# Quads of four batches in a gated attention block: skip and keys in 64x64 tiles, x loaded in two layouts

## The chip, the cores and the metric

The kernel runs on one core of a Trainium2 chip. Its time is the device time of one execution in microseconds (us). A core has TensorE (PE in the profile; PEld is its weight loading), VectorE (DVE), ScalarE (ACT), GpSimd (POOL) and SyncE (SP), each with a queue of instructions that it takes in order. They wait for each other by semaphores. SBUF is the working memory of 128 partitions; TensorE writes to eight PSUM banks.

## The reference

x is (32, 64, 512) in float32, the context (32, 64, 128). For each of the 32 batches, with C = 64 channels, N = 512 and M = 128:

```python
def _L0_xattn_ref(pcd_up, pcd_down, Wq, Wk, Wv, Wskip):
    q = jnp.einsum('oc,bcn->bon', Wq, pcd_up)
    k = jnp.einsum('oc,bcm->bom', Wk, pcd_down)
    v = jnp.einsum('oc,bcm->bom', Wv, pcd_down)
    energy = jnp.einsum('bcn,bcm->bnm', q, k) / scale        # scale = sqrt(64)
    attention = jax.nn.softmax(energy, axis=-1)
    x = jnp.einsum('bnm,bcm->bcn', attention, v)
    skip = jnp.einsum('oc,bcn->bon', Wskip, pcd_up)
    return skip + x
...
x = x + jnp.tanh(g_xattn[0]) * _L0_xattn_ref(_layernorm(x), ctx, Wq, Wk, Wv, Wskip)
x = x + jnp.tanh(g_ffn[0]) * (scale * (_layernorm(x) @ (2 * kernel - 1)))     # kernel: 512 x 512 of 0 and 1
```

## The kernel before

Two batches of 64 channels fill the 128 partitions and make a pair; there are 16 pairs (t = 0 to 15). Wq and Wk are multiplied into one 64x64 matrix once (`score_w`), so that the keys are this matrix times the context, and the scores are the normalized x (`up`) times the keys. `score_w`, `skip_w` and `value_w` are 128x128 matrices with the 64x64 weight twice on the diagonal, so one full matmul serves both batches of a pair. tanh of the first gate is multiplied into `skip_w` and `value_w`.

For a pair the work goes around the engines like this:

- VectorE measures x (`measure_x`, L455), makes the small statistics (`statistics`, L461), GpSimd raises the variance to the power -1/2 (`rstd_of`, L610), and VectorE writes `up` (`normalize`, L478).
- TensorE makes the scores (`scores`, L234): 8 matmuls of 64 rows, in turn for the one batch (upper half of the array) and the other (lower half), each half with its PSUM bank. The probabilities come with 512 rows of n and 128 columns of m for each batch.
- VectorE takes the maxima (`maxima`, L483), one instruction for each batch b. ScalarE takes the exponentials with sums (`exponentials`, L380, four instructions for each b), VectorE the reciprocals (`invert`, L488), GpSimd multiplies by them (`divide`, L615).
- TensorE turns the probabilities (`turn_probs`, L251), ScalarE copies them out (`copy_probs`, L388), TensorE makes the values times them (`values`, L260: two matmuls of 128 rows, one in the left columns for the first batch, one in the right for the second) onto the bank where `skip` (L243, one full matmul of 512 columns) had started the sum.
- VectorE adds x (`residual`, L492) and measures the result x1 (`measure_x1`, L459); GpSimd normalizes it (`normalize_x1`, L624). ScalarE rounds it to 16 bits (`head`, L395), and GpSimd takes what is left (`rest`, L632). Both parts are transposed by DMA (`turn`, SyncE).
- TensorE multiplies both by the signs (`ffn`, L272, 4 + 4 matmuls), VectorE adds x1 (`result`, L498), SyncE stores.

Every engine's order is written out by hand. In the steady loop TensorE does for t = 4 to 15:

```python
                scores(t)
                values(t - 2)
...
                ffn(t - 4)
                turn_probs(t - 1, 0)
                turn_probs(t - 1, 1)
                skip(t)
```

The eight PSUM banks are two for scores, two for turned probabilities, two for attention sums, two for sign products (in the start also for keys and values). There is one set of score banks, so `scores(t)` waits until both exponentials of pair t - 1 are done. The tail turns x1 of the last two pairs on TensorE (`turn_x1`) instead of by DMA.

In the start SyncE issues x in 16 loads of 256 KB and the signs (256 KB) as the fourth. ScalarE issues the weights and the context (pair 0, then 1 to 3, then the rest), and GpSimd the three gate scalars, spread over all partitions. `keep_warm` is a run of matmuls on zeros.

Of the kernel before, what the change touches and what calls it, by code (L numbers as in the profile page):

```python
# [8 lines left out]
ALU = mybir.AluOpType  # L9
# [6 lines left out]
def flamingo_gated_block(nc, x, ctx, g_xattn, g_ffn, Wq, Wk, Wv, Wskip, signs, scale, out):  # L16
    B, C, N = x.shape
    M = ctx.shape[2]
    PAIRS = B * C // P
    NT = N // P  # L20
    LAST = PAIRS - 1
    AHEAD = 4
# [3 lines left out]
    x_pairs = x.rearrange("(t b) c n -> (b c) t n", b=2)  # L26
    ctx_pairs = ctx.rearrange("(t b) c m -> (b c) t m", b=2)
    out_pairs = out.rearrange("(t b) c n -> (b c) t n", b=2)
    halves = [slice(0, C), slice(C, 2 * C)]

    KEY_GROUPS = [(0, 1), (1, 4), (4, 8), (8, 12), (12, 16)]
    VALUE_GROUPS = [(0, 4), (4, 8), (8, 12), (12, 16)]

    with ExitStack() as stack:
# [11 lines left out]
        minus_half = sbuf("minus_half", [P, 2])  # L46
# [4 lines left out]
        gates = sbuf("gates", [P, 4])  # L51
        tanh_gates = sbuf("tanh_gates", [P, 2])
        ffn_gain = sbuf("ffn_gain", [P, 1])
        signs_raw = sbuf("signs_raw", [P, NT, N], U8)
        signs_sb = sbuf("signs_sb", [P, NT, N], F16)
        score_w = sbuf("score_w", [P, P])
        skip_w = sbuf("skip_w", [P, P])
        value_w = sbuf("value_w", [P, P])


        x_all = sbuf("x_all", [P, PAIRS, N])
        x1 = sbuf("x1", [P, PAIRS, N])
        up = sbuf("up", [P, PAIRS, N])
        ctx_in = sbuf("ctx_in", [P, PAIRS, M])
        keys = sbuf("keys", [P, PAIRS, M])
# [3 lines left out]
        inv_sums = sbuf("inv_sums", [P, PAIRS, 2, NT])  # L69

        ROUNDS = PAIRS + AHEAD
        moments = sbuf("moments", [P, ROUNDS, 2, 6])
        mean_var = sbuf("mean_var", [P, ROUNDS, 2, 2])
        var_eps = sbuf("var_eps", [P, ROUNDS, 2])
        minus_mean = sbuf("minus_mean", [P, ROUNDS, 2])
        rstd = sbuf("rstd", [P, ROUNDS, 2])


        probs = sbuf("probs", [P, 2, 2, NT, M])
# [7 lines left out]
        ps_scores = [bank(f"ps_scores{b}", [P, NT, M]) for b in range(2)]  # L87
        ps_probs_t = [bank(f"ps_probs_t{b}", [P, N]) for b in range(2)]
        ps_attn = [bank(f"ps_attn{k}", [P, N]) for k in range(2)]
        ps_ffn = [bank(f"ps_ffn{k}", [P, N]) for k in range(2)]  # L90

        ps_values, ps_keys = ps_ffn
        late_turned = {LAST - 1 + b: ps_probs_t[b][:, :].rearrange("p (k m) -> p k m", k=NT) for b in range(2)}
        setup_banks = [ps_attn[0][:, 0:P], ps_probs_t[0][:, 0:C], ps_probs_t[1][:, 0:C]]
        last_halves = [(slice(0, N // 2), ps_ffn[1]), (slice(N // 2, N), ps_attn[0])]

        x_loaded = [sem(f"x_loaded{t}") for t in range(PAIRS)]
        ctx_loaded = [sem(f"ctx_loaded{k}") for k in range(3)]
# [10 lines left out]
        ident_ready = sem("ident_ready")  # L109
        tanh_ready = sem("tanh_ready")  # L110
        gain_ready = sem("gain_ready")
        signs_ready = sem("signs_ready")
        w_products = sem("w_products")
# [3 lines left out]
        first_keys_ready = sem("first_keys_ready")  # L117
        keys_ready = sem("keys_ready")
# [3 lines left out]
        x1_measured = sem("x1_measured")  # L122
        aggregated = sem("aggregated")
        stats_ready = sem("stats_ready")
        rstd_ready = sem("rstd_ready")
        up_ready = sem("up_ready")
        scores_made = sem("scores_made")
# [20 lines left out]
        def ctx_part(t):  # L148
            return 0 if t == 0 else 1 if t < 4 else 2

        def measured(g):
            return slice(0 if g < PAIRS else 1, 2 if g >= AHEAD else 1)

        @block.sync
        def _(sp):
            def load_x(t):
                sp.dma_start(x_all[:, t, :], x_pairs[:, t, :]).then_inc(x_loaded[t], 16)

            def turn(t):
                par = t % 2  # L160

                if t >= 2:
                    sp.wait_ge(ffn_made, t - 1)
                sp.wait_ge(hi_ready, t + 1)
                sp.dma_start_transpose(turned_hi[:, par, :, :], flat_hi[:, par, :]).then_inc(hi_landed[par], 16)
                sp.wait_ge(lo_ready, t + 1)
                sp.dma_start_transpose(turned_lo[:, par, :, :], flat_lo[:, par, :]).then_inc(lo_landed[par], 16)

            def store(t):
                sp.wait_ge(out_ready, t + 1)  # L170
                sp.dma_start(out_pairs[:, t, :], x_all[:, t, :]).then_inc(stored, 16)
# [5 lines left out]
            for t in range(3, PAIRS):  # L177
                load_x(t)
            for t in range(2):
                turn(t)  # L180
            for t in range(2, LAST - 1):
                store(t - 2)
                turn(t)
            for t in range(LAST - 3, LAST):
                store(t)
            for k, (cols, _) in enumerate(last_halves):
                sp.wait_ge(out_ready, LAST + 1 + k)
                sp.dma_start(out_pairs[:, LAST, cols], x_all[:, LAST, cols]).then_inc(stored, 16)
            sp.wait_ge(stored, 16 * (PAIRS + 1))

        @block.tensor
        def _(pe):
            def keep_warm(count):
                for _ in range(count):
                    pe.matmul(ps_ffn[0][:, 0:P], zeros[:, :], zeros[:, :], start=True, stop=True)

            def make_keys(k):
                first, end = KEY_GROUPS[k]
                pe.wait_ge(ctx_loaded[ctx_part(first)], 16)
                if k == 0:  # L200
                    pe.wait_ge(w_ready, 1)
                elif k == 1:
                    pe.wait_ge(first_keys_ready, 1)
                else:
                    pe.wait_ge(keys_ready, k - 1)
                pe.matmul(ps_keys[:, 0:(end - first) * M], score_w[:, :],
                          ctx_in[:, first:end, :].rearrange("p t m -> p (t m)"),
                          start=True, stop=True).then_inc(keys_made, 1)

            def make_values(k, held):  # L210
                first, end = VALUE_GROUPS[k]
                pe.wait_ge(ctx_loaded[ctx_part(end - 1)], 16)
                if k == 0:
                    pe.wait_ge(w_ready, 2)
                else:
                    pe.wait_ge(vals_ready, k)
                if k == 3:

                    pe.wait_ge(keys_ready, len(KEY_GROUPS) - 1)
                for i, t in enumerate(range(first, end)):  # L220
                    mm = pe.matmul(held[:, i * P:(i + 1) * P], ctx_in[:, t, :], value_w[:, :], start=True, stop=True)
                mm.then_inc(vals_made, 1)

            def scores(t):
                pe.wait_ge(up_ready, t + 1)
                if t == 0:
                    pe.wait_ge(first_keys_ready, 1)
                else:
                    pe.wait_ge(keys_ready, t // 4 + 1)

                    pe.wait_ge(exp_ready, 2 * t)
                for j in range(NT):
                    for b, half in enumerate(halves):
                        mm = pe.matmul(ps_scores[b][:, j, :], up[half, t, j * P:(j + 1) * P], keys[half, t, :],  # L234
                                       start=True, stop=True)
                mm.then_inc(scores_made, 1)

            def skip(t):
                if t == 0:
                    pe.wait_ge(w_ready, 3)  # L240
                if t >= 2:
                    pe.wait_ge(x1_ready, t - 1)
                pe.matmul(ps_attn[t % 2][:, :], skip_w[:, :], up[:, t, :], start=True, stop=False,  # L243
                          skip_group_check=True)

            def turn_probs(t, b):
                pe.wait_ge(probs_ready, 2 * t + b + 1)
                if t >= 1:
                    pe.wait_ge(probs_t_ready[b], t)
                for j in range(NT):  # L250
                    mm = pe.transpose(ps_probs_t[b][:, j * P:(j + 1) * P], probs[:, t % 2, b, j, :], ident[:, :])  # L251
                mm.then_inc(probs_turned, 1)

            def values(t):
                if t % 4 == 0:
                    pe.wait_ge(vals_ready, t // 4 + 1)
                pe.wait_ge(probs_t_ready[0], t + 1)
                pe.wait_ge(probs_t_ready[1], t + 1)
                for b, half in enumerate(halves):
                    mm = pe.matmul(ps_attn[t % 2][half, :], vals[:, t, half], probs_t[:, t % 2, b, :],  # L260
                                   start=False, stop=True, skip_group_check=True)
                mm.then_inc(attn_made, 1)

            def ffn_part(t, part, sums_to, cols=slice(0, N)):
# [421 lines left out]
```

## Time and profile before

| | |
|---|---|
| median of three timed runs | 125.72 us (124.93 to 126.73) |
| profiled execution, its time | 125.11 us |
| span of its instructions | 123.0 us |
| mean granted TensorE clock | 0.958 |
| TensorE, VectorE, GpSimd, ScalarE busy | 108.9, 90.1, 80.8, 72.8 us |
| read from HBM, written | 5.60 MB, 4.19 MB |

The span runs from the first to the last instruction; some 2.1 us of the time lie around it. Busy shares are means over the start, the steady loop and the tail, which have different limits. Matmuls are pipelined, so what one costs is read from start to next start and not from its duration.

### The profile page before, as it was taken

To read this page: it belongs to the slowest core of one execution; us is meant where nothing else is said; L and a number is where in the kernel's file an instruction comes from. 1 tells how busy PE (TensorE), PEld (TensorE's weight loads), DVE (VectorE), ACT (ScalarE), POOL (GpSimd) and SP (SyncE) were. 2 spreads that over 40 slices of the span, in tenths; PEclk is the share of its full clock that TensorE was granted. 3 is DMA by queue.
4 is the path that set the end of the run, shared out by engine and by line. 5 is a ranking of instruction groups with operands and counts; after the bars stand their busy time and mean duration, and the time that the engine had idled before them with its cause. 6 is when DMAs were issued, how large, how long until landed. Compare 5 with 4: busy or idle time off the path is not lost. (4 is left out here: it accounts for less than half of the span.)

```text
span 123.0 us, 2300 instructions
## 1 busy us (share of the span) xinstructions
PE 108.9 (89%) x696; PEld 63.3 (51%) x696; DVE 90.1 (73%) x236; ACT 72.8 (59%) x307; POOL 80.8 (66%) x94
## 2 busy tenths in 40 slices
PE   6423797699997999999999999999999999999991
PEld 6313675365464555645546455546464646443560
DVE  1360359957979798888897979797978876847962
ACT  0041026296685959675959595959595958981110
POOL 6312101981797978777979788797979798896100
PEclk9975569999999999999999999999999999999999
DMA  4859995000022224243342433425242425444134
GB/s 103 182 181 381 400 385 183 12 0 5 0 42 43 43 43 133 43 133 87 79 125 58 126 62 109 80 91 91 88 85 85 88 87 89 128 128 85 51 120 171
DMA packets 23163, 13.61 MB, mean 111 GB/s; under 512 B 16368, under 2 KB 19184, under 8 KB 23152
## 3 DMA queue, kind: packets, MB, share of 16 engines
q1 hardware_dynamic: 20512, 12.33, 35.4%
q10 hardware_dynamic: 2544, 1.15, 3.3%
q8 instruction: 5, 0.08, 0.3%
q14 instruction: 6, 0.05, 0.1%
q0 software_dynamic: 96, 0.00, 0.1%
HBM read 5.60 MB, written 4.19 MB: 80 GB/s over the span
## 5 line engine op out<-in xcount | busy, mean ns | idle before, releaser
L380 ACT ACTIVATE probs<-ps_scores,minus_max 128x128 f32<-128x128 f32 x128 | 44.8, 374 | 10.8 <-DVE minus_max L483 10.7
L615 POOL TENSOR_TENSOR probs<-probs,inv_sums 128x512 f32<-128x512 f32 x32 | 33.9, 1061 | 6.8 <-DVE inv_sums L488 6.8
L610 POOL TENSOR_TENSOR rstd<-var_eps,minus_half 128x2 f32<-128x2 f32 (+1 forms) x20 | 12.7, 636 | 22.8 <-DVE var_eps L473 22.8
L380 ACT ACTIVATION_READ_ACCUMULATOR probs<-ps_scores,minus_max 128x1 f32 x128 | 27.5, 215 | 0.0
L483 DVE TENSOR_REDUCE minus_max<-ps_scores 128x4 f32<-128x512 f32 x32 | 20.5, 682 | 4.9 <-PE ps_scores L234 4.9
L234 PEld LDWEIGHTS ps_scores<-keys,up 64*128 64x128 f32 x256 | 16.6, 196 | 14.3 <-issue 12.1
L234 PE MATMUL ps_scores<-keys,up 64*128 64x128 f32 x256 | 19.5, 294 | 2.4 <-ACT probs L380 2.4
L395 ACT ACTIVATE flat_hi<-x_normed 128x512 f16<-128x512 f32 x14 | 8.8, 630 | 17.9 <-POOL x_normed L624 17.9
L388 ACT ACTIVATE probs_t<-ps_probs_t 128x512 f32<-128x512 f32 x32 | 17.9, 631 | 0.9 <-PE ps_probs_t L251 0.9
L251 PEld LDWEIGHTS ps_probs_t<-ident,probs 128*128 128x128 f32 x128 | 14.9, 141 | 4.7 <-POOL probs L615 1.3
L260 PE MATMUL ps_attn<-probs_t,vals 128*64 128x512 f32 x64 | 17.3, 618 | 0.0
L251 PE MATMUL ps_probs_t<-ident,probs 128*128 128x128 f32 x128 | 17.0, 274 | 0.2
L243 PE MATMUL ps_attn<-up,skip_w 128*128 128x512 f32 x32 | 16.5, 596 | 0.0
L632 POOL TENSOR_TENSOR flat_lo<-x_normed,flat_hi 128x512 f16<-128x512 f32 x14 | 16.1, 1153 | 0.0
L272 PE MATMUL ps_ffn<-signs_sb,turned_hi 128*128 128x512 f16 (+1 forms) x64 | 16.1, 374 | 0.0
L272 PE MATMUL ps_ffn<-signs_sb,turned_lo 128*128 128x512 f16 (+1 forms) x64 | 16.0, 373 | 0.0
L624 POOL TENSOR_SCALAR x_normed<-x,minus_mean,rstd 128x512 f32<-128x512 f32 x15 | 14.2, 944 | 1.6
L488 DVE RECIPROCAL inv_sums<-sums 128x4 f32<-128x4 f32 x32 | 5.6, 174 | 10.5 <-ACT probs L380 10.5
L492 DVE TENSOR_TENSOR x<-ps_attn,x_all 128x512 f32<-128x512 f32 x16 | 10.9, 681 | 2.3 <-PE ps_attn L260 2.3
L455 DVE BATCH_NORM_STATS2 moments<-x_all 128x6 f32<-128x512 f32 x16 | 10.9, 679 | 2.0 <-DMA x_all<-in_x 2.0
L272 PEld LDWEIGHTS ps_ffn<-signs_sb,turned_hi 128*128 128x128 f16 x64 | 5.4, 98 | 12.5 <-issue 8.7
L498 DVE SCALAR_TENSOR_TENSOR x_all<-ps_ffn,ffn_gain,x 128x512 f32<-128x512 f32 x15 | 10.9, 726 | 0.4 <-PE ps_ffn L272 0.4
(56 smaller groups left out, 96.6 us busy)
## 6 DMA issues: line engine op xcount, KB each, us to landing
x_all<-in_x SPq DMA_DIRECT2D x16, 256.0 KB, 9.0
out<-x_all SPq DMA_DIRECT2D x15, 256.0 KB, 2.0
ctx_in<-in_ctx ACTq DMA_DIRECT2D x1, 768.0 KB, 11.0
signs_raw<-in_L_ffn_kernel SPq DMA_DIRECT2D x1, 256.0 KB, 9.5
out<-x_all SPq DMA_DIRECT2D x2, 128.0 KB, 1.7
turned_hi<-flat_hi SPq DMA_TRANSPOSE x14, 2.4
turned_lo<-flat_lo SPq DMA_TRANSPOSE x14, 2.4
ctx_in<-in_ctx ACTq DMA_DIRECT2D x1, 192.0 KB, 11.7
```

What stands on the lines that cost most here:

```text
L234: mm = pe.matmul(ps_scores[b][:, j, :], up[half, t, j * P:(j + 1) * P], keys[half, t, :], start=True, stop=True)
L243: pe.matmul(ps_attn[t % 2][:, :], skip_w[:, :], up[:, t, :], start=True, stop=False, skip_group_check=True)
L251: mm = pe.transpose(ps_probs_t[b][:, j * P:(j + 1) * P], probs[:, t % 2, b, j, :], ident[:, :])
L260: mm = pe.matmul(ps_attn[t % 2][half, :], vals[:, t, half], probs_t[:, t % 2, b, :], start=False, stop=True, skip_group_check=True)
L272: mm = pe.matmul(sums_to[:, cols], turned[:, t % 2, k, :], signs_sb[:, k, cols], start=part == 0 and k == 0, stop=part == 1 and k == NT - 1)
L380: last = nc.scalar.activation(probs[:, t % 2, b, j, :], ps_scores[b][:, j, :], ACT.Exp, bias=minus_max[:, t, b, j:j + 1], accum_out=sums[: ...
L388: nc.scalar.activation(probs_t[:, t % 2, b, :], ps_probs_t[b][:, :], ACT.Copy).then_inc(probs_t_ready[b], 1)
L483: nc.vector.tensor_reduce(minus_max[:, t, b, :], ps_scores[b][:, :, :], AX_X, ALU.max, negate=True).then_inc(max_ready, 1)
L610: nc.gpsimd.tensor_tensor(rstd[:, g, cols], var_eps[:, g, cols], minus_half[:, cols], ALU.pow).then_inc(rstd_ready, 1)
L615: nc.gpsimd.tensor_tensor(probs[:, t % 2, b, :, :], probs[:, t % 2, b, :, :], inv_sums[:, t, b, :, None].broadcast_to([P, NT, M]), ALU.mul ...
L624: nc.gpsimd.tensor_scalar(x1_normed[:, t % 2, :], x1[:, t, :], minus_mean[:, t + AHEAD, 1:2], rstd[:, t + AHEAD, 1:2], ALU.add, ALU.mult). ...
L632: nc.gpsimd.tensor_tensor(flat_lo[:, t % 2, :], x1_normed[:, t % 2, :], flat_hi[:, t % 2, :], ALU.subtract).then_inc(lo_ready, 1)
```

## The change

Four batches 4q to 4q + 3 make a quad (q = 0 to 7). x is loaded twice. The first copy goes straight to `up`, is measured there and normalized in place; its pair t = 2q + p has batches 4q + p and 4q + 2 + p in its partition halves. The second copy (`x_all`, 512 KB for each quad) has batches 4q, 4q + 1 and 4q + 2, 4q + 3 together; the residual and the results use it. So the one row half of `up` holds the two batches of the one result, the other row half those of the other, and the skip of a quad is four matmuls of 64x64, each in its own quarter of the array. The same goes for the keys. `score_w` and `skip_w` are no longer diagonal; they have the 64x64 weight once in each row half. Scores have two sets of banks; the turned probabilities share banks with attention sums, sign products and, at the end, scores. The loop runs over quads, with the scores of two pairs together and the values of two results together. VectorE takes one reciprocal for each pair, and the small statistics of x1 (two results) and x (two pairs) are made once for a quad, with one power on GpSimd, from quad 4 on; x of the first eight pairs has its own statistics. GpSimd normalizes x of pairs 2 to 5. The gates are loaded as one row of three numbers and spread by a matmul with a row of ones; ScalarE and not VectorE scales the value and skip weights. Context and gates are issued by SyncE. Stores are of 512 KB; the last ones are halved between the queues of SyncE and ScalarE.

The loop of TensorE and the new skip, keys and values:

```diff
+                for s in range(2):
+                    for p, rows in enumerate(halves):
+                        mm = pe.matmul(ps_keys[p][halves[s], 0:(end - first) * M], score_w[rows, :],
+                                       ctx_in[rows, 2 * first + s:2 * end:2, :],
+                                       start=True, stop=True, skip_group_check=True)
...
             def scores(t):
-                    pe.wait_ge(exp_ready, 2 * t)
+                if t >= 2:
+                    pe.wait_ge(exp_ready, 2 * t - 2)
...
-                pe.matmul(ps_attn[t % 2][:, :], skip_w[:, :], up[:, t, :], start=True, stop=False,
-                          skip_group_check=True)
+                for p in range(2):
+                    for r, rows in enumerate(halves):
+                        pe.matmul(ps_attn[r][halves[p], :], skip_w[rows, :], up[rows, 2 * q + p, :],
+                                  start=True, stop=False, skip_group_check=True)
...
+                for p, half in enumerate(halves):
+                    mm = pe.matmul(ps_attn[r][half, :], vals[:, u, half], probs_t[:, p, r, :],
                                    start=False, stop=True, skip_group_check=True)
...
+            for q in range(4, QUADS - 1):
+                v, f = q - 2, q - 3
+                scores(2 * q)
+                scores(2 * q + 1)
+                skip(v)
+                values(2 * v)
+                values(2 * v + 1)
+                turn_probs(2 * q - 2, 0)
+                ffn(2 * f, 0)
+                turn_probs(2 * q - 2, 1)
+                turn_probs(2 * q - 1, 0)
+                ffn(2 * f + 1, 0)
+                ffn(2 * f, 1)
+                ffn(2 * f + 1, 1)
+                turn_probs(2 * q - 1, 1)
```

The loops of ScalarE, VectorE and GpSimd:

```diff
+            for q in range(4, QUADS - 1):
+                exponentials(2 * q, 0)
+                exponentials(2 * q, 1)
+                copy_probs(2 * q - 2, 0)
+                exponentials(2 * q + 1, 0)
+                copy_probs(2 * q - 1, 0)
+                copy_probs(2 * q - 2, 1)
+                exponentials(2 * q + 1, 1)
+                head(2 * q - 4)
+                copy_probs(2 * q - 1, 1)
+                head(2 * q - 3)
...
+            for q in range(4, QUADS):
+                v, f = q - 2, q - 3
+                result(2 * f - 1)
+                for b in range(2):
+                    maxima(2 * q, b)
+                for b in range(2):
+                    maxima(2 * q + 1, b)
+                residual(2 * v)
+                residual(2 * v + 1)
+                measure_x1(2 * v)
+                invert(2 * q)
+                measure_x1(2 * v + 1)
+                statistics(q)
+                if 2 * q + 4 < PAIRS:
+                    measure_x(2 * q + 4)
+                    measure_x(2 * q + 5)
+                if 2 * q + 2 < PAIRS:
+                    normalize(2 * q + 2)
+                    normalize(2 * q + 3)
+                result(2 * f)
+                invert(2 * q + 1)
...
+            for q in range(4, QUADS - 1):
+                v = q - 2
+                divide(2 * q, 0)
+                rstd_of(q, q - 1, round_columns(q))
+                normalize_x1(2 * v)
+                normalize_x1(2 * v + 1)
+                rest(2 * v)
+                rest(2 * v + 1)
+                divide(2 * q, 1)
+                divide(2 * q + 1, 0)
+                divide(2 * q + 1, 1)
```

The start on TensorE, ScalarE and SyncE, and TensorE's end:

```diff
+            load_x(0)
+            for k, scalar in enumerate((g_xattn, g_ffn, scale)):
+                sp.dma_start(gates[:, k:k + 1], scalar[None, :]).then_inc(gates_loaded, 16)
+            load_ctx(0)
             load_x(1)
             load_x(2)
+            load_ctx(1)
+            load_x(3)
+            load_ctx(2)
+            load_x(7)
+            load_x(4)
+            load_residual(0)
+            load_x(5)
+            sp.wait_ge(x_loaded[7], 16)
             sp.dma_start(signs_raw[:, :, :], signs.rearrange("(k p) f -> p k f", p=P)).then_inc(signs_loaded, 16)
...
             scores(0)
+            mm.then_inc(w_turned_made, 1)
+            pe.wait_ge(gates_loaded, 48)
+            pe.wait_ge(consts_set, 2)
+            pe.matmul(gates_spread, ones_row[:, :], gates[:, 0:3], start=True, stop=True).then_inc(gates_made, 1)
+
             make_keys(1)
             scores(1)
+            make_values(0)
             make_keys(2)
+            scores(2)
+            make_values(1)
+            make_values(2)
+            make_values(3)
+            scores(3)
...
+            copy_keys(0, 0)
+            act.wait_ge(gates_made, 1)
+            nc.scalar.activation(tanh_gates[:, :], gates_spread[:, 0:2], ACT.Tanh).then_inc(tanh_ready, 1)
+            nc.scalar.activation(ffn_scale[:, :], gates_spread[:, 2:3], ACT.Copy).then_inc(scale_ready, 1)
...
+            last.then_inc(w_ready, 1)
+            nc.scalar.activation(skip_w[:, :], w_turned[1], ACT.Identity,
+                                 scale=tanh_gates[:, 0:1]).then_inc(w_ready, 1)
             exponentials(0, 0)
+            copy_keys(1, 0)
             exponentials(0, 1)
...
+            skip(QUADS - 2)
+            values(LAST - 3)
+            values(LAST - 2)
+            turn_probs(LAST - 1, 0)
+            ffn(LAST - 5, 0)
+            turn_probs(LAST - 1, 1)
             turn_probs(LAST, 0)
+            turn_probs(LAST, 1)
+            skip(QUADS - 1)
             values(LAST - 1)
+            ffn(LAST - 5, 1)
+            ffn(LAST - 4, 0)
+            ffn(LAST - 4, 1)
             values(LAST)
```

## Rows read from the trace of the kernel before

**Rows 1.** The page: busy time, share of the span, instructions.

```profile
PE 108.9 (89%) x696; PEld 63.3 (51%) x696; DVE 90.1 (73%) x236; ACT 72.8 (59%) x307; POOL 80.8 (66%) x94
```

**Rows 2.** Timeline of TensorE, steady loop: start, duration (us), engine, line, operation, count.

```profile
62.43 1.16 PE L234 MATMUL ps_scores<-keys,up 64*128 64x128 f32 x16
63.53 1.08 PE L260 MATMUL ps_attn<-probs_t,vals 128*64 128x512 f32 x4
64.54 1.04 PE L272 MATMUL ps_ffn<-signs_sb,turned_hi 128*128 128x512 f16 x4
...
66.28 1.04 PE L251 MATMUL ps_probs_t<-ident,probs 128*128 128x128 f32 x8
67.15 1.02 PE L243 MATMUL ps_attn<-up,skip_w 128*128 128x512 f32 x2
68.10 1.16 PE L234 MATMUL ps_scores<-keys,up 64*128 64x128 f32 x16
...
79.66 1.16 PE L234 MATMUL ps_scores<-keys,up 64*128 64x128 f32 x16 [0.15 <-ACT probs L380]
...
85.55 1.16 PE L234 MATMUL ps_scores<-keys,up 64*128 64x128 f32 x16 [0.15 <-ACT probs L380]
```

**Rows 3.** Timeline of TensorE in the fill; in brackets idle time before.

```profile
11.03 0.80 PE L206 MATMUL ps_ffn<-ctx_in,score_w 128*128 128x128 f32 x2 [4.12 <-DMA ctx_in<-in_ctx]
...
13.18 0.33 PE L318 MATMUL ps_probs_t<-ident,wv_twice 64*128 64x64 f32 x1 [0.92 <-DMA wskip_twice<-in_L_xattn_Wskip]
...
14.70 2.08 PE L234 MATMUL ps_scores<-keys,up 64*128 64x128 f32 x16
...
44.45 1.16 PE L234 MATMUL ps_scores<-keys,up 64*128 64x128 f32 x16
```

**Rows 4.** Timeline of ScalarE, first block of exponentials and start of the next.

```profile
17.55 0.37 ACT L380 ACTIVATE probs<-ps_scores,minus_max 128x128 f32<-128x128 f32 x1 [5.32 <-DVE minus_max L483]
...
18.93 0.38 ACT L380 ACTIVATE probs<-ps_scores,minus_max 128x128 f32<-128x128 f32 x1
```

**Rows 5.** Timeline of TensorE, its end.

```profile
119.32 0.60 PE L272 MATMUL ps_ffn<-signs_sb,turned_lo 128*128 128x256 f16 x4
119.75 0.60 PE L272 MATMUL ps_attn<-signs_sb,turned_lo 128*128 128x256 f16 x4
```

**Rows 6.** Timeline of TensorE's weight loads, those of the values.

```profile
63.52 0.20 PEld L260 LDWEIGHTS ps_attn<-probs_t,vals 128*64 128x64 f32 x4
```

**Rows 7.** Windows: stretch, length, busy PE, PEld, DVE, ACT, POOL, clock, DMA share.

```profile
7.50:14.60 7.10, 2.65 (x10) 2.14 (x10) 2.04 (x6) 0.61 (x3) 1.77 (x3) 0.50 1.01 357
40.00:80.00 40.00, 39.85 (x263) 22.02 (x264) 34.01 (x91) 30.59 (x133) 32.39 (x34) 1.00 0.35 86
```

**Rows 8.** Groups by line, GpSimd: busy us, mean ns, idle before.

```profile
L615 POOL TENSOR_TENSOR probs<-probs,inv_sums 128x512 f32<-128x512 f32 x32 | 33.9, 1061 | 6.8 <-DVE inv_sums L488 6.8
L632 POOL TENSOR_TENSOR flat_lo<-x_normed,flat_hi 128x512 f16<-128x512 f32 x14 | 16.1, 1153 | 0.0
L624 POOL TENSOR_SCALAR x_normed<-x,minus_mean,rstd 128x512 f32<-128x512 f32 x15 | 14.2, 944 | 1.6
L610 POOL TENSOR_TENSOR rstd<-var_eps,minus_half 128x2 f32<-128x2 f32 (+1 forms) x20 | 12.7, 636 | 22.8 <-DVE var_eps L473 22.8
L646 POOL TENSOR_SCALAR signs_sb<-signs_raw 128x512 f16<-128x512 uint8 x4 | 2.4, 617 | 2.6 <-DMA signs_raw<-in_L_ffn_kernel 2.6
```

**Rows 9.** DMA issues: queue, count, KB each, median us to landing.

```profile
x_all<-in_x SPq DMA_DIRECT2D x16, 256.0 KB, 9.0
...
turned_hi<-flat_hi SPq DMA_TRANSPOSE x14, 2.4
...
ctx_in<-in_ctx ACTq DMA_DIRECT2D x1, 64.0 KB, 9.0
...
wskip_twice<-in_L_xattn_Wskip ACTq DMA_DIRECT2D x1, 32.0 KB, 9.7
...
wq_sb<-in_L_xattn_Wq ACTq DMA_DIRECT2D x1, 16.0 KB, 4.5
```

More of the change, by code:

```diff
@@ L206, in make_keys @@
[L206 to L210, printed above, removed]
+                    pe.wait_ge(score_w_ready, 1)
+                else:
+                    for ready in keys_ready:
+                        pe.wait_ge(ready, k)
+                for s in range(2):
[3 more added lines that the diff above has]
+                                       start=True, stop=True, skip_group_check=True)
@@ L347, in _ @@
[L347 to L357 removed]
+            scores(5)
+            turn_probs(3, 0)
+            skip(1)
+            values(2)
+            scores(6)
+            turn_probs(3, 1)
@@ new lines, in statistics @@
+            def statistics(g, results=(0, 1)):
+                cols = slice(round_columns(g).start + results[0], 3 + results[-1])
+                for p in range(2):
+                    if scales_x(g):
+                        dve.wait_ge(x_measured, 2 * g + 3 + p)
+                        nc.vector.bn_aggr(mean_var[:, g, p, :], x_moments[:, 2 * g + 2 + p, :])
+                for r in results:
+                    dve.wait_ge(x1_measured, 2 * g - 3 + r)
+                    last = nc.vector.bn_aggr(mean_var[:, g, 2 + r, :], x1_moments[:, 2 * g - 4 + r, :])
+                done = min(g, QUADS) - 1 + (results[-1] if g > QUADS else 0) + (g > QUADS)
@@ new lines, in _ @@
+            invert(3)
+            measure_x1(0)
+            residual(1)
+            measure_x1(1)
+            statistics(2)
+            maxima(5, 0)
+            invert(4)
+            first_statistics(6)
+            maxima(5, 1)
+            first_statistics(7)
+            normalize(6)
+            residual(2)
+            measure_x(8)
+            maxima(6, 0)
+            normalize(7)
+            maxima(6, 1)
+            measure_x(9)
+            invert(5)
+            measure_x(10)
@@ new lines, in _ @@
+            maxima(7, 0)
+            measure_x1(2)
+            residual(3)
+            measure_x1(3)
+            statistics(3)
+            maxima(7, 1)
+            measure_x(11)
+            normalize(8)
+            dve.wait_ge(gain_ready, 1)
+            result(0)
+            invert(6)
+            normalize(9)
+            invert(7)
+            for q in range(4, QUADS):
[19 more added lines that the diff above has]
+                invert(2 * q + 1)
```

822 lines of the change are left out of this document (484 added, 338 removed).

## The prediction, made before the changed kernel was run

> **What bounds the kernel now.** I read the page first: TensorE is busy 108.9 of 123.0 us, the other three 72.8 to 90.1 [rows 1]. Busy shares don't name a bound, so the next view is TensorE's own order of time in one round of the steady loop. From the scores of pair 8 (62.43) to those of pair 9 (68.10) its pieces start at 62.43, 63.53, 64.54, 66.28 and 67.15: scores 1.10 us, values 1.01, the two halves of the product with the signs 1.74 (0.87 each), turning of probabilities 0.87, skip 0.95, sum 5.67, with no idle time [rows 2]. TensorE is the bound there. From pair 11 on, a round takes 5.89 (79.66 to 85.55), with 0.15 idle charged to ScalarE's exponentials: the one set of score banks must be read before the next scores are written [rows 2]. The third stage is the fill. The first scores start at 14.70 behind the keys (11.03, waiting for the context) and the turned weights (13.18, waiting for the last weight) [rows 3], and the first exponentials at 17.55 [rows 4]. The scores of pairs 0 to 5 are 5.95 apart (14.70 to 44.45, five steps) [rows 3]. Last, the tail: TensorE's last two groups of four products start at 119.32 and 119.75; 0.44 later, at 120.2, it is done [rows 5]. The 2.8 us behind it are the last result and store. So of the chain only the fill and TensorE's own work are to be had.
>
> **Do matmuls in different tiles of the array run together?** The change stands on this. A skip is one full matmul (two instructions of 512 columns), start to next start 0.95 us. The values are two matmuls of the same length in the two column halves (four instructions), and take 1.01, not 1.9 [rows 2]. The scores are 8 matmuls of 128 columns in two row halves and take 1.10; the turning is 4 full ones and takes 0.87, which is 0.218 each, so that 8 in turn would be 1.74 [rows 2]. So two column halves run together, and two row halves too. Nothing in the trace shows both at once, as the four 64x64 tiles of the new skip and keys need. Bounds: all four together 0.86 (two passes of 0.43) for the skip of four batches; one after another 4 x 0.86 = 3.45. I take 0.86, because the halves are shown in each direction, and because each row half writes a bank of its own, as the scores do.
>
> A rule speaks against it. The four weight loads of the values come within 0.20 us at 63.52 while the first matmuls, in the same rows, run on until after 63.9 [rows 2, 6]. The Trainium skill, in "TensorE: Matmul & The Clock Gate", Part 3, says that a weight load overlaps a running matmul only where the row group differs; by that, two column tiles in the same rows would take turns and a skip would cost 1.7 instead of 0.86. The row contradicts it for full-height tiles. No run here shows it for 64x64.
>
> **A change of tile shape** costs about 0.1: the scores would be 8 x 0.112 = 0.90 by their pace and take 1.10; values 0.86 and 1.01; skip 0.86 and 0.95 [rows 2]. Before, there are three changes for each pair, so six for two; after, four for a quad (scores, skip, values, the rest).
>
> **TensorE for a quad, after.** Scores 2 x 0.90, skip 0.86, values 2 x 0.86, signs 4 x 0.87, turning 2 x 0.87, changes of shape 4 x 0.1: 1.80 + 0.86 + 1.72 + 3.48 + 1.74 + 0.40 = 10.0. Before it is 11.34 (later 11.78).
>
> **Do the other engines keep up with 10.0?** In 40 to 80 us (40 / 5.67 = 7.05 pairs) VectorE is busy 34.0, ScalarE 30.6, GpSimd 32.4 [rows 7], so for two pairs 9.6, 8.7, 9.2. VectorE loses two short reciprocals and half of the small statistics (about 0.6): 9.0. GpSimd loses one power of 0.64 [rows 8]: 8.6 busy, about 9.2 with the hops around the statistics. ScalarE keeps 8.7. All fit, but at 87 to 92%. I laid one quad out by the orders in the diff, time 0 at its first scores. VectorE: four maxima until 3.7, waits for the first values until 4.0, residuals until 5.5, two measurements until 6.7, statistics 7.35, two x measurements 8.5, two normalizations 9.5, result 10.15, reciprocal, result 10.95; the next maxima can begin at 11.3. ScalarE: exponentials from 2.1, waits for the first turning (5.4), then runs on until 11.35, next due 12.1. GpSimd: first division 6.2, last 15.75, next due 16.2. The last exponentials end at 9.8, and the second scores of the next quad need them at 10.9, so the 0.15 wait of the score banks goes. The slack is 0.35 to 1.1, so a loop of 10.0 is possible, with little in hand.
>
> **The fill.** ScalarE's queue loses three context loads and GpSimd's three gate loads. SyncE takes them on, ahead of x of pair 1: gates and first context are then issued at about 1.2 to 3.9, and all later x wait behind them in SyncE. The 256 KB of signs, in the queue at 2.11 before, go behind six x loads; the second copy of x (4.2 MB more) also lies behind what the first pairs need. What starts the scores is the last weight (3.31 + 9.7 = 13.0 before; issued at 2.7 now) and the first context (1.99 + 9.0 = 11.0 before; issued at 3.2). With the 4.5 of the second weight they would be there at 7.2 and 7.7; with 9.7 and 9.0 at 12.4 and 12.2 [rows 9]. I take 11.5 and scores at 12.0 (bounds 8.5 and 14.7). The first exponentials came 2.85 behind the scores; now tanh, a copy and three scalings of weights (0.2 to 0.3 each) stand ahead of them on ScalarE, behind a small gate product that TensorE makes after the scores: 3.7, so 15.7. Clock: between 7.5 and 14.6 it stood at half, the 1.2 GHz level, with TensorE idle from 6.9 to 11.0, and the first scores took 2.08 us instead of 1.16 [rows 3, 7]; I take them as slow again.
>
> Until the scores of pair 8, ScalarE has 16 blocks of exponentials at 1.37 (four at the 0.34 pace of [rows 4]), 12 copies of 0.55, 4 heads of 0.54, one copy of keys of 0.6: 31.3, so it is free at 47.0 and the scores of pair 8 need be there at 45.0 (2.0 ahead). GpSimd, from the first division at 18.6: 16 divisions 16.6, six powers 3.7, two normalizations of x 1.9, signs 2.4, four of x1 4.0, four rests 4.6: 33.2 [rows 8], free at 51.8. Its division of pair 8 is due 6.2 after the scores, so the scores are in effect at 45.6 or later. VectorE has about 31.6 from 14.1 on: 45.7, due at 46.9. TensorE itself needs 29 from 12.0: 41. Four engines meet here, in long handwritten orders of waits; I add 1.9 for waits that no row can show: **pair 8 at 47.5** (bounds 44 and 51), against 62.43 before. Before, four more sign products and one more turning had been done by then, so this is not all gain.
>
> **From pair 8 to the end.** Three quads of 10.0 and the closing scores, skip, values, turning and products of the same size: 40.0. Then skip of quad 6 0.96, values 1.9, four turnings of half a pair and the sign half between 2.6, skip 0.96, values 1.0, sign halves 2.6, values 1.05, and the closing products and turnings 0.87 + 0.57 + 1.73 + 0.57 + 2.6 + 1.76: 19.2. Sum 59.2, with 1.0 for stalls of a loop at 90% on three sides 60.2. What the divisions of the last pair start (turning, copy, values, residual, measurement, power, normalization, turning, head, rest: some 8 us up to the last products) lies beside 11 us of TensorE work queued before its end, so it costs nothing; without that cover it would be up to 3. Behind TensorE 2.8 as before; the last pair's stores are split on two queues, which I cost at nothing, between -0.5 and +0.5.
>
> Span 47.5 + 60.2 + 2.8 = 110.5. The profiled run has 125.11 at a span of 123.0, so 2.1 around it: 112.6. It is 0.6 below the median of the three timed runs, 125.72: **113.2**.
>
> **Costs taken as nothing.** x twice: the DMA engines stand at 35% in the steady stretch [rows 7], 4.2 MB more over 100 us is 42 GB/s, and each residual load is issued three quads ahead. Transposes have 5 us between the head and their use; they land in 2.4 [rows 9]. Keys go from four matmuls of about 1.0 behind the first to two groups, in the fill, under ScalarE's chain. Turning and sign products are unchanged.
>
> **Rivals.**
> 1. Tiles two at a time (the page's rule, and what a conflict in reading would also do): +0.86 for each skip on the bound, quads 2 to 7: 5.2, giving 118.4. Against it, the overlapping loads and starts of the values [rows 2, 6]. 9%.
> 2. Another engine's ring sets the pace. For it: VectorE at 9.0 and GpSimd at 9.2 of 10.0, 0.35 slack, queues in strict order. At 11.0 a quad, four quads of the loop and one of the tail cost 5, the fill 1: 119. Against it: the layout closes. 20%.
> 3. The fill gives nothing: the first scores still at 14.7, or x and residuals landing late. An x landed 9.0 after its issue, median [rows 9]. +2.7 to +5, giving 116 to 118. 12%.
> 4. The slower side: 64x64 tiles run one after another. 3.45 - 0.86 = 2.6 more for each skip, six on the bound, 15.5: 129. It decides against the change from about 2.1 more for each skip, thus a skip of 3.0 us; below that the change still gains. The trace has no such case; both halves alone speak against it. 4%.
> The forecast has 55%.
>
> The range takes in the forecast's own bounds (pair 8 at 44: 109.7) and rivals 1 to 3: 109.7 to 119.5. A difference under 2% (2.5 us) can't be told from none. Faster by more: 0.91. Within: 0.05, from a mix of rivals 1, 2 and 3. Slower: 0.04.
>
> **What would show it.** TensorE's timeline: eight instructions of a 64x64 skip within about 1.0 us (1.8 would be rival 1, 3.5 rival 4); quads 8 to 14 10.0 to 10.5 apart, TensorE without idle time. More idle on TensorE, charged to divisions or VectorE, is rival 2. First scores at 12, pair 8 at 47.5. It goes wrong above all if the fill's waits are larger than 1.9, since four queues meet there.

## The result: 173.7 us, 38% slower, where 113.2 was forecast

| kernel | median us | ratio to before, 95% interval |
|---|---|---|
| before | 126.2 (4 runs) | |
| changed | 173.7 (4 runs) | 1.380 [1.365, 1.395] |

The forecast was wrong in sign and far outside its range. The profiled execution took 174.7 us, with a span of 172.9.

The page of the changed kernel, its busy line and its slices (40 equal slices of 4.3 us, in tenths; the second line is the share of the 16 DMA engines):

```profile
PE 113.6 (66%) x736; PEld 66.5 (38%) x736; DVE 86.2 (50%) x205; ACT 75.4 (44%) x312; POOL 78.4 (45%) x91
...
PE   7243085950838981640006991599999999999891
...
DMA  1113331413224111111995492923545836234464
```

VectorE, ScalarE and GpSimd are busy for half of the span or less, and TensorE has 5 us more of busy time in a span that grew by 50 [rows 1]. But from the 27th slice (112 us) to the last but one TensorE's digits are 8 or 9. The kernel has two parts: one that starves until about 110 us, and one that runs. So one reads the running part first, against the forecast. TensorE's timeline over one quad:

```profile
128.19 2.06 PE L330 MATMUL ps_scores<-keys,up 64*128 64x128 f32 x32
130.17 1.09 PE L348 MATMUL ps_attn<-up,skip_w 64*64 64x512 f32 x8
131.19 1.94 PE L372 MATMUL ps_attn<-probs_t,vals 128*64 128x512 f32 x8
133.06 0.66 PE L365 MATMUL ps_turned<-ident,probs 128*128 128x128 f32 x4
...
137.88 0.60 PE L365 MATMUL ps_attn<-ident,probs 128*128 128x128 f32 x4
138.41 2.06 PE L330 MATMUL ps_scores<-keys,up 64*128 64x128 f32 x32
```

The answer to [rows 2]: a quad takes 10.22 us (128.19 to 138.41) without idle time, against 11.34 for two pairs before and 10.0 forecast. The skip of four batches starts its eight instructions at 130.17 and the next work starts at 131.19: 1.02 us, with its change of shape, against 0.96 forecast and 0.95 for a skip of two batches before. The four 64x64 tiles run together.

Then the part that starves, in TensorE's timeline (in brackets idle time and what ended it):

```profile
12.05 2.08 PE L330 MATMUL ps_scores<-keys,up 64*128 64x128 f32 x16
...
22.24 1.56 PE L302 MATMUL ps_attn<-ctx_in,score_w 64*64 64x384 f32 x8 [7.60 <-DMA ctx_in<-in_ctx]
...
44.04 1.09 PE L365 MATMUL ps_turned<-ident,probs 128*128 128x128 f32 x4 [6.87 <-DVE vals L653]
...
70.49 2.08 PE L330 MATMUL ps_scores<-keys,up 64*128 64x128 f32 x16 [5.08 <-DVE up L699]
...
92.46 1.87 PE L384 MATMUL ps_ffn<-signs_sb,turned_hi 128*128 128x512 f16 x4 [17.04 <-DMA turned_hi<-flat_hi]
...
98.87 2.06 PE L330 MATMUL ps_scores<-keys,up 64*128 64x128 f32 x32
...
110.21 1.87 PE L384 MATMUL ps_ffn<-signs_sb,turned_hi 128*128 128x512 f16 x4 [5.81 <-DMA turned_hi<-flat_hi]
```

The first scores are at 12.05, as forecast (12.0). Those of pair 8 are at 98.87 and not at 47.5: that is where the time went. The view of the waits says who starved first, and SyncE's own timeline why:

```profile
DVE x_moments L658 <- DMA up<-in_x: 49.7, 9, 8.6
```

```profile
6.46 5.17 SPq L221 DMA_DIRECT2D ctx_in<-in_ctx  x1
11.67 4.24 SPq L213 DMA_DIRECT2D up<-in_x  x1
15.95 3.92 SPq L221 DMA_DIRECT2D ctx_in<-in_ctx  x1
19.91 7.55 SPq L213 DMA_DIRECT2D up<-in_x  x2
...
52.25 23.53 SPq L213 DMA_DIRECT2D up<-in_x  x5
75.82 5.20 SPq L217 DMA_DIRECT2D x_all<-in_x  x1
81.06 5.54 SPq L228 DMA_TRANSPOSE turned_hi<-flat_hi  x2
```

VectorE waits 49.7 us for x in nine waits. From 6.5 us on SyncE needs some 4 to 5 us to issue most loads; with the old x loads it was 0.43 (median). In these times it waits for no semaphore (its two such waits in this stretch, 2.2 us before the signs and 2.6 before x of pair 6, lie between the issues, and are for x loads to land), so I read it as a full queue to the DMA engines. The first transposes are issued at 81, against 35 before, though ScalarE had their first data ready at 64.0. And the windows of two stretches in which little but x loads, then one of the running loop (columns as in [rows 7], the last is GB/s):

```profile
24.00:29.00 5.00, 3.67 (x24) 3.25 (x24) 1.24 (x4) 1.75 (x9) 0.31 (x1) 1.00 0.14 45
60.00:70.00 10.00, 4.55 (x40) 2.21 (x36) 5.40 (x17) 6.20 (x25) 8.43 (x10) 0.92 0.13 49
128.00:138.00 10.00, 10.00 (x81) 5.68 (x80) 8.19 (x21) 8.67 (x38) 9.01 (x9) 1.00 0.59 158
```

With a full queue, the DMA engines are busy for 13% from 60 to 70 us and move 49 GB/s. 13% is two engines of sixteen (0.125); in the running loop they reach 59% and 158 GB/s. In the diff, the new source of an x load is `x_pairs[q, p]` of shape (2, 64, 512): its first dimension is 2, as the two batches are not neighbours in HBM. The theory (N, for narrow, below): such a load runs on as many DMA engines as that leading dimension allows, here two. What the experiments call the fault is this shape of the load.

### The profile page after: what moved, and what is told of

It is laid out like the page before. It is cut to its first block, busy times and chain, and to the rows that moved or that the text cites. A ratio compares the mean times of both kernels' runs of the same rounds, so it can differ in the third digit from the quotient of the medians.

```text
span 172.9 us, 2367 instructions
## 1 busy us (share of the span) xinstructions
PE 113.6 (66%) x736; PEld 66.5 (38%) x736; DVE 86.2 (50%) x205; ACT 75.4 (44%) x312; POOL 78.4 (45%) x91
## 4 chain that ended last, share of the span: by engine, by line
SPq 36%; PE 24%; DMA 23%; POOL 7%; DVE 4%; issue 2%; ACT 1%; POOLq 0%; DVEq 0%; ACTq 0%
SPq L213 21%; DMA turned_hi<-flat_hi 13%; DMA up<-in_x 10%; SPq L217 8%; PE ps_ffn L384 6%; SPq L221 5%; PE ps_attn L384 4%; PE ps_scores L330 3%; PE ps_attn L372 3%; POOL probs L886 2%; PE ps_attn L365 2%; POOL flat_lo L904 2%; PE ps_attn L348 2%; POOL x_normed L896 2%; PE ps_turned L365 2%
## 5 line engine op out<-in xcount | busy, mean ns | idle before, releaser
L658 DVE BATCH_NORM_STATS2 x_moments<-up 128x6 f32<-128x512 f32 x16 | 10.8, 685 | 49.7 <-DMA up<-in_x 49.7
L384 PE MATMUL ps_ffn<-signs_sb,turned_hi 128*128 128x512 f16 x28 | 8.9, 448 | 22.9 <-DMA turned_hi<-flat_hi 22.9
L871 POOL TENSOR_TENSOR first_rstd<-first_var_eps,minus_half 128x1 f32<-128x1 f32 x8 | 4.8, 601 | 33.5 <-DVE first_var_eps L670 33.5
L365 PE MATMUL ps_turned<-ident,probs 128*128 128x128 f32 x64 | 11.9, 317 | 6.9 <-DVE vals L653 6.9
L540 ACT ACTIVATE probs_t<-ps_turned 128x512 f32<-128x512 f32 x16 | 9.7, 606 | 15.3 <-PE ps_turned L365 15.1
L719 DVE SCALAR_TENSOR_TENSOR x_all<-ps_ffn,ffn_gain,x 128x512 f32<-128x512 f32 x7 | 5.2, 743 | 20.1 <-PE ps_ffn L384 20.1
L365 PEld LDWEIGHTS ps_turned<-ident,probs 128*128 128x128 f32 x64 | 8.4, 162 | 14.9 <-issue 12.2
L540 ACT ACTIVATE probs_t<-ps_attn 128x512 f32<-128x512 f32 x10 | 6.1, 608 | 15.5 <-PE ps_attn L365 15.5
L348 PE MATMUL ps_attn<-up,skip_w 64*64 64x512 f32 x64 | 9.6, 673 | 3.3 <-DVE vals L653 3.3
L662 DVE BATCH_NORM_STATS2 x_moments<-x 128x6 f32<-128x512 f32 x16 | 10.7, 673 | 0.1
```

The costliest lines, as they stand in the source:

```text
L365: mm = pe.transpose(held[:, j * P:(j + 1) * P], probs[:, t % 4, b, j, :], ident[:, :])
L384: mm = pe.matmul(sums_to[:, cols], turned[:, u % 2, k, :], signs_sb[:, k, cols], start=part == 0 and k == 0, stop=part == 1 and k == NT - 1)
L540: nc.scalar.activation(probs_t[:, t % 2, b, :], turned_bank(t, b)[:, :], ACT.Copy).then_inc(probs_t_ready[b], 1)
```

## The experiments

All against the kernel before on the same chip.

**1. Halve the load (`a1_halves`).** The same bytes, with 64 leading:

```diff
-                sp.dma_start(up[:, t, :], x_pairs[t // 2, t % 2]).then_inc(x_loaded[t], 16)
+                for h, rows in enumerate(halves):
+                    sp.dma_start(up[rows, t, :], x_pairs[t // 2, t % 2, h]).then_inc(x_loaded[t], 16)
```

(and the waits for it count 32).

> The changed kernel with one edit: each x load for up is two DMAs of 64 partitions (one batch each) instead of one DMA whose source has a leading dimension of 2. Theory N (narrow load: a load whose source leads with 2 runs on 2 of the 16 DMA engines, 5 us for each 256 KB, and SyncE, ScalarE, VectorE all wait behind it): the x loads land at 0.9 us each as in the kernel before, the first eight x are there by 25 us, and the time is 108 to 118 us, near the 113 of the prediction. Theory B (x twice is too many bytes, or SyncE's one queue holds too much): nothing changes for the bytes and there are 16 issues more, so 150 us or more. Theory O (the long orders of the fill wait on each other in a bad way whatever the loads do): 130 to 150 us.

Measured: 111.8 us, 0.884 [0.874, 0.894]. The fault is worth 61.9 us, more than the whole loss of 47.5; theories B (too many bytes) and O (the orders of the fill) fall. The windows of this kernel, the fill and three quads, then its TensorE timeline at the first and ninth pair's scores:

```profile
12.00:23.00 11.00, 10.66 (x106) 8.76 (x106) 10.18 (x28) 9.71 (x50) 8.12 (x10) 1.00 1.00 256
42.50:73.70 31.20, 30.96 (x243) 17.58 (x242) 28.74 (x67) 27.40 (x116) 29.32 (x30) 1.00 0.62 171
```

```profile
6.99 2.08 PE L331 MATMUL ps_scores<-keys,up 64*128 64x128 f32 x16
...
42.45 2.06 PE L331 MATMUL ps_scores<-keys,up 64*128 64x128 f32 x32
...
52.94 2.06 PE L331 MATMUL ps_scores<-keys,up 64*128 64x128 f32 x32
...
73.69 2.06 PE L331 MATMUL ps_scores<-keys,up 64*128 64x128 f32 x32
```

Now the DMA engines are at 1.00 in the fill, and TensorE is idle for 0.24 us of 31.2 in the three quads.

**2. Put only the fault into the kernel before (`b1_two_rows`).**

```diff
-    x_pairs = x.rearrange("(t b) c n -> (b c) t n", b=2)
+    x_pairs = x.rearrange("(q h p) c n -> q p h c n", h=2, p=2)
...
-                sp.dma_start(x_all[:, t, :], x_pairs[:, t, :]).then_inc(x_loaded[t], 16)
+                sp.dma_start(x_all[:, t, :], x_pairs[t // 2, t % 2]).then_inc(x_loaded[t], 16)
```

> The kernel before with the x loads of the changed kernel: the source of pair 2q + p is batches 4q + p and 4q + 2 + p, a leading dimension of 2, the same bytes and count. x then meets the context of other batches, so the output is another one; the work is the same. Theory N: each load takes about 5.3 us, the 16 loads end near 88 us, and as SyncE issues the first transpose behind them all, that moves from 36 to about 80 us; time 150 to 175 us. Theory B or O: 126 us as before, within 2%.

Measured: 179.3 us, 1.419 [1.397, 1.441], a little over what N gave. The last 13 loads take SyncE 63.6 us, 4.9 each, and the first transpose comes at 76.5, 32 us after ScalarE had its data ready (44.5). In this kernel, 52 us slower, TensorE waits for it once, for 42.0 us (SyncE's timeline, then a line of the view of the waits):

```profile
12.81 63.63 SPq L157 DMA_DIRECT2D x_all<-in_x  x13
76.49 9.63 SPq L165 DMA_TRANSPOSE turned_hi<-flat_hi  x1
```

```profile
PE ps_ffn L272 <- DMA turned_hi<-flat_hi: 42.0, 1, 42.0
```

**3. Twice the bytes (`b2_x_twice`).** The new load; its eight calls stand between and behind the x loads:

```diff
+            def load_again(q):
+                both = slice(2 * q, 2 * q + 2)
+                sp.dma_start(x_again[:, both, :], x_pairs[:, both, :]).then_inc(again_loaded, 16)
```

> The kernel before with x loaded a second time into a buffer that nobody reads: eight loads of 512 KB between the others, all with 128 partitions leading. Theory N: 4.2 MB more at 308 GB/s are 13.6 us of loading, which ends near 36 us, about when the first transposes are issued; 126 to 131 us. Theory B: the second copy is what costs, 145 us or more.

Measured: 129.8 us, 1.028 [1.017, 1.038]. The second copy costs some 3 us here, where everything is loaded ahead of the first transpose. It is not free, as the prediction had it, but it isn't the loss. What it costs in the changed kernel, where the copies come later, no run parts.

**4. One number, the leading dimension (`b3_lead4`, `b5_lead8`, `b4_lead16`).** The kernel before, its x loads read with s leading; s = 4, 8 and 16:

```diff
+    x_pairs = x.rearrange("(t b) (c s) n -> t s (b c) n", b=2, s=4)
```

> The kernel before with the source of each x load read with its rows in another order, so that the leading dimension is 4 (then 32 rows four apart, then 512 columns); bytes, packets and the destination are the same, the rows of x land in other partitions. Theory N, engines in use equal the leading dimension up to 16: half of the time of a leading 2, about 2.6 us for each 256 KB while nothing else loads (5.3 for a leading 2), last x at 42 to 50 us, time 130 to 140 us. Theory S, it is the stride and not the number (rows apart are slow to read): slow in all of the three runs of this kind.

> As the run before it, with a leading dimension of 8 (then 16 rows eight apart). Theory N: about 1.3 us for each load, last x at 25 to 30 us, before the first transpose is due, so the time is 125 to 130 us. Theory S: as slow as a leading 4 or 2.

> As the run before it, with a leading dimension of 16 (then 8 rows sixteen apart). Theory N: all engines, 0.85 us for each load as in the kernel before, last x near 23 us, time 124 to 128 us. Theory S: slow, over 135 us.

Measured, one run each beside 125.9 for the kernel before. The issue time is the median of 16 loads on SyncE; share and GB/s are of a window of 4 us in the loading (26 to 30 us; for 16 and 128 from 16 to 20, as they are through sooner).

| leading dimension | issue, us | share of DMA engines | GB/s | time, us |
|---|---|---|---|---|
| 2 (experiment 2) | 5.00 | 0.15 | 55 | 179.3 |
| 4 | 2.44 | 0.28 | 106 | 137.9 |
| 8 | 1.33 | 0.53 | 203 | 131.7 |
| 16 | 0.60 | 1.08 | 313 | 128.5 |
| 128 (before) | 0.43 | 1.02 | 348 | 125.9 |

Windows of `b3_lead4`, `b5_lead8` and `b4_lead16`, one each:

```profile
26.00:30.00 4.00, 4.00 (x16) 3.22 (x15) 1.62 (x4) 0.08 (x1) 0.07 (x1) 0.50 0.28 106
```

```profile
26.00:30.00 4.00, 2.44 (x5) 1.41 (x6) 0.32 (x1) 0.31 (x2) 0.00 (x0) 0.50 0.53 203
```

```profile
16.00:20.00 4.00, 2.86 (x26) 1.87 (x24) 3.82 (x11) 2.25 (x14) 1.23 (x3) 1.00 1.08 313
```

Share and rate double with each doubling up to 8: a quarter of the engines at 4, a half at 8, some 25 to 27 GB/s for each. So theory S, the stride, falls: the kernel with rows 16 apart is the fastest of the three. Nor is it that the source has a third dimension, which the one for 16 has too. At 16 it is the old rate less a tenth. The times of 131.7 and 128.5 are above what was expected; single runs, beside a kernel whose own runs spread from 124 to 127.4, show the order, not tenths.

The Trainium skill states it, in "DMA: Bandwidth & Descriptors", section "Why a DMA increments its semaphore by 16 and not by 1": of each side's access pattern the slowest dimension larger than 1 is taken, and the largest number of engines up to 16 that divides both sizes is used. By that 2, 4, 8 and 16 give 0.125, 0.25, 0.5 and 1. The traces agree. The Trainium skill also advises, in the rules for kernel authors of "DMA: Bandwidth & Descriptors", against splitting a transfer into partition halves, since both halves share the engines; here, where the whole has 2 leading, the halves are the cure (experiment 1).

**5. Two issuing queues (`b6_two_queues`).** Experiment 2 with three of the loads issued by ScalarE:

```diff
+            for t in (1, 3, 5):
+                act.dma_start(x_all[:, t, :], x_pairs[t // 2, t % 2]).then_inc(x_loaded[t], 16)
```

> The kernel before with the leading-2 loads, of which pairs 1, 3 and 5 are issued by ScalarE behind the weights and the first contexts, the rest by SyncE. Theory N with the same two engines for either queue: the DMA engines stay at about 12% and 50 GB/s while x loads, and the pairs land no faster in sum; 175 to 185 us. Theory Q, one queue is what is slow: about 100 GB/s while both load, and 10 to 16 us less than with one queue (179.3), so 163 to 169.

Measured, one run: 178.4 us. From 16 to 20 us, with both queues loading, the engines stand at 0.13 and 51 GB/s, as with one queue. So both queues share what two engines move; theory Q falls. The window:

```profile
16.00:20.00 4.00, 2.24 (x9) 0.87 (x6) 0.00 (x0) 0.00 (x0) 0.00 (x0) 0.73 0.13 51
```

**6. Only the late loads narrow (`a6_late_narrow`).** `a1_halves`, but pairs 8 to 15 loaded as in the changed kernel:

```diff
+                if t >= 8:
+                    sp.dma_start(up[:, t, :], x_pairs[t // 2, t % 2]).then_inc(x_loaded[t], 16)
+                    return
```

> The half-load kernel, but pairs 8 to 15 are loaded as in the changed kernel, with a leading dimension of 2. It parts the cost of the narrow loads: eight of them are 5 us each, 42 us of two engines. Transposes and stores that use all 16 engines and are issued behind them must wait for these two. If only the hunger of the first eight pairs costs: under 116 us. If the narrow loads also hold up what is queued behind them (the first transposes landed at 92 us in the changed kernel, 11 us after their issue): 125 to 145 us.

Measured: 141.2 us, 1.129 [1.122, 1.136], so 29.7 above the 111.6 of the same batch. These pairs' x is needed late; what suffers first is what stands behind it in the queue. SyncE's timeline and a row of TensorE's:

```profile
20.26 22.13 SPq L214 DMA_DIRECT2D up<-in_x  x5
42.43 5.20 SPq L221 DMA_DIRECT2D x_all<-in_x  x1
47.67 6.88 SPq L232 DMA_TRANSPOSE turned_hi<-flat_hi  x2
```

```profile
59.04 1.86 PE L388 MATMUL ps_ffn<-signs_sb,turned_hi 128*128 128x512 f16 x4 [19.05 <-DMA turned_hi<-flat_hi]
```

TensorE stands still for 19 us for a transpose that was issued at 47.7 and lands at 59. ScalarE had its data ready at 35.3, so it stood 12 us in SyncE's queue, and then took 11.2 to land instead of 2.4. With the next one TensorE's idle time for transposes is 24.0 us. So narrow loads of the late pairs alone cost 29.7 us, and most of it goes through what is held up behind them. Not all of it need be: VectorE also waited 8.2 us, until 45.9, for x of pair 9, and no run has late x without late transposes. That the first eight pairs' loads cost the other 32 of 61.9 is a subtraction; it holds only if the two parts add, which isn't shown.

**7. What a skip is worth (`a2_skip_twice`).** `a1_halves` with

```diff
-                for p in range(2):
+                for p in (0, 1, 0, 1):
```

> The kernel of the two half loads (first of this batch) with each quad's four 64x64 skip matmuls issued twice, so that the second four begin the sums anew; the output is the same. It prices a skip on TensorE's path. With the four tiles running together and TensorE the bound from the third quad on: 0.86 us for each of 6 to 8 skips, 5.2 to 6.9 us more than the kernel without. If the tiles ran one after another: 2.6 or more for each, over 15 us. If TensorE isn't the bound in the steady loop: under 3 us.

Measured: 117.4 us against 111.8 beside it: 5.7 more, the price of 6.6 skips at 0.86. The trace has the price itself, TensorE's timeline:

```profile
67.78 2.06 PE L331 MATMUL ps_scores<-keys,up 64*128 64x128 f32 x32
69.77 1.95 PE L349 MATMUL ps_attn<-up,skip_w 64*64 64x512 f32 x16
71.65 1.94 PE L373 MATMUL ps_attn<-probs_t,vals 128*64 128x512 f32 x8
```

A doubled skip takes 1.88 (69.77 to 71.65) instead of 1.02, so four more 64x64 tiles cost 0.86 and run together. A quad takes 11.08 (45.62 to 78.86, three quads), which is 10.22 + 0.86, with no idle time: in the loop TensorE is the bound. Against the 10.4 of `a1_halves` it is 0.67 more, so 0.2 of each of its quads was a stall that the longer skip fills. How the rest of the 5.7 falls on fill and tail these two traces don't part well: pair 8 comes 3.2 later here, with only two skips before it.

**8. A better version? (`a5_halves_again`, `a3_quad_halves`, `a4_gates_later`).** Three versions, timed side by side.

> The changed kernel with its x loads halved, once more beside the next two, to compare them on one chip: 111 to 113 us.

> From pair 4 on, a load takes one partition half of a whole quad (64 partitions leading, two batches of 2 KB each), so there are as many load instructions as in the changed kernel and all engines are used. If issuing 16 loads more on SyncE costs something in the half-load kernel: 0.5 to 1.5 us less than that. If only the engines in use matter: the same within 0.5 us.

> The half-load kernel with the three gate loads behind x of pair 1 and the second context ahead of x of pair 2. If the loads' order still sets the start: first context 1.3 us earlier, and 0.5 to 1.5 us less. If the first exponentials wait for the gates in any case, or the later fill takes it up: the same within 0.5 us.

The edits beside `a1_halves`, a load of half a quad, and the order of the start:

```diff
+            def load_quad(q):
+                for h, rows in enumerate(halves):
+                    sp.dma_start(up[rows, 2 * q:2 * q + 2, :],
+                                 x_pairs[q, :, h].rearrange("p c n -> c p n")).then_inc(x_loaded[2 * q], 16)
...
             load_x(0)
+            load_ctx(0)
+            load_x(1)
             for k, scalar in enumerate((g_xattn, g_ffn, scale)):
```

Measured: 111.6 (0.886 [0.880, 0.893]), 111.3 (0.887 [0.881, 0.894]) and 112.1 us (0.894 [0.887, 0.900]). `a3_quad_halves` has 20 x loads against 32 (the changed kernel has 16, so the count was not quite that of its expectation), and the 12 issues it saves are worth nothing that can be measured. The gates' place gains nothing: in `a4_gates_later` the first scores are at 6.92, in `a5_halves_again` at 6.85. The halved loads, in either form, are the best version, 11% faster than the kernel before.

## Why the prediction was wrong, step by step

**The step that failed** is in two places of the text: "Costs taken as nothing. x twice: ..." and, in the fill, loads that land as [rows 9] have them. Both priced the new x loads by the old ones. The part on the change counted their bytes, their queue and their order, and never their shape, though the diff shows that the source is no longer one block of 128 rows. I costed an edit by its size alone, and the row I took it from was one of another access pattern. Measured: 4.9 us for each 256 KB (experiment 2; 4.7 in the five loads at 52.25 of the changed kernel), where 348 GB/s in the kernel before are 0.75. "Rival 3, x landing late" had the place and a price of 2.7 to 5 us; the mechanism at full size is 61.9. No rival had a mechanism of loads that slows the whole queue, so the slower side got 4%.

**The fill.** Pair 8's scores: 47.5 forecast (bounds 44 and 51), 98.9 in the changed kernel. Without the fault they are at 42.5, a little below the lower bound: the first scores come at 7.0 and not 12.0 (bounds 8.5 and 14.7), as the first context lands in 2.6 us instead of the 9.0 that I took from the crowded queue before. The 12.05 of the changed kernel matched 12.0 by accident: there VectorE waits until 9.5 for the narrow x of pair 0 and makes `score_w`, for which the keys wait, only behind it. From the first scores to pair 8 it is 35.5, as forecast with the 1.9 for waits in it. That the 1.9 is right is not shown; from 20 to 42 us all four engines are busy for 20.1 to 21.0 us of 22.

**The loop.** 10.0 forecast, 10.22 in the changed kernel, 10.4 without the fault (42.45 to 73.69, three quads). Right in mechanism: shapes, counts and the change of 0.1 held. Rival 2, another engine's ring, shows in part only: two of the three quads take 10.5, the third 10.22, with 0.24 us of idle time charged to a result of VectorE.

**Tiles together.** Right; rival 1 (1.8) and rival 4 (3.5) fall (1.02 for a skip, experiment 7). The rule of the Trainium skill about weight loads ("TensorE: Matmul & The Clock Gate", Part 3) is not borne out for 64x64 tiles in the same rows either: eight weight loads and eight matmuls of 64x512 start within 1.02 us.

**From pair 8 to the end.** 60.2 forecast; without the fault TensorE starts its last eight products at 104.39 and needs 0.87 for them, so 62.8; 1.2 of the 2.6 more is the loop. 3.5 us are behind it, 2.8 forecast. The span is 108.8 against 110.5.

**The sum** 113.2 was thus nearly the time of the kernel with wide loads (111.8), with errors in it that partly cancel: -5.0 in the fill, +2.6 from pair 8 to TensorE's end, +0.7 behind it. That says nothing in its favour: the kernel that was to be predicted had narrow loads, and its diff showed them.

## What to carry to other kernels

Price a DMA by its access pattern, not its bytes: look at the outermost dimension larger than 1 on either side, and if it is under 16, expect no more than that many sixteenths of the bandwidth. The runs show it for 2, 4 and 8 on the source's side; the rest is the rule cited in experiment 4. Split such a transfer into several whose partitions lead. When a view shows a full queue and a low share of the DMA engines, the share itself gives the number of engines, as in the table. A narrow transfer also holds up the wide ones queued behind it, so look for its cost far from its own consumer: in experiment 2 in one wait of 42 us for a transpose.

## What the runs showed of the hardware that I had not expected

- A load led by 2 moves about 50 GB/s, and the issuing engine is held for 5.0 us (2.44 for 4, 1.33 for 8, 0.43 to 0.6 for 16 or more), though it waits for no semaphore. An issuing queue that is held moves every later DMA of that engine: the first transpose went from 35 to 76 us in experiment 2, while its data came only 9.6 us later.
- Wide DMAs behind narrow ones land late: the first transpose of the changed kernel, issued at 81.06, took 11.3 us to land and fed TensorE at 92.46, where 2.4 us is the median. I read it as its part on the two busy engines standing behind their narrow work; no view used here lists single engines.
- The clock granted to TensorE was lower with the starved engines: 0.862 in the mean in the profiled execution (0.81 to 0.87 in all of them), 1.0 with the halved loads (0.97 to 1.0). It was 0.59 from 76 to 90 us, where TensorE did nothing, and 0.50, the 1.2 GHz level, from 70 to 72 us: there the scores of pair 7, behind 5.08 us of idle time, took 2.08 us instead of 1.16. The record doesn't follow idle time everywhere: it stays at 1.00 from 14.7 to 22 us, where TensorE does nothing either, and the scores at 23.73 take 2.08 all the same. What the clock costs of the 61.9 us is not parted from the waits.
